# Last attention layer: probabilities turned by VectorE squares and transfers, unsplit value products, two score tiles

## What was changed

In the last layer the turns on TensorE and the splits of probabilities and values go. VectorE transposes 32 x 32 squares of each scaled tile, SyncE starts 16 transfers for each group of four tiles (one pair of heads) in two halves, and TensorE multiplies the moved halves with unsplit values, 64 columns wide, in quarters of eight products. Odd score tiles go to the two banks that held the turned probabilities. The values of a pair are read at steps 7 to 10 after its first tile, and the first output products take the pairs in another order. The other hunks rename helpers for the first layer.

```diff
-VALUE = (8, 10, 4)
-SCORES = (4, 2, 1)
+VALUE = (8, 10, 10)
+SCORES = (4, 2, 2)
-VALUE_AFTER = 9
+VALUE_AFTER = (0, 9, 7)
+OWN_EARLY = {24: ((0, 1, 2), (0, 1, 2, 3)), 25: ((3, 4, 5), (0, 1, 2, 3)), 28: ((0, 1, 2, 3, 4, 5), (4,))}
...
+            if kind == 2 and g % 2:
+                return ptb[:].rearrange("p a b -> p (a b)")
...
+            def own_steps(u):
+                for s in range(u.tiles + 4):
+                    if s % 2 == 0 and s // GROUP + 2 < KV[2]:
+                        weights(u, u.place("vk"[s % GROUP // 2], s // GROUP + 2))
+                    if s == GROUP:
+                        sp.wait_ge(S["xn_ready"], u.at("xn_ready", CH))
+                        sp.wait_ge(S["picked"], u.at("picked", QUARTERS + 1))
+                        for c in range(CH):
+                            sp.dma_start(wo_all[:, c], wo_in[u.layer, c]).then_inc(wo_in_all, 16)
+                    if s % GROUP == 1 and s > GROUP:
+                        for half in range(2):
+                            move(u, 2 * (s // GROUP - 1) + half)
...
-                    for b in range(BANKS[kind]):
...
-                        if kind == 2:
-                            pe.wait_ge(S["low_done"], u.at("low_done", 2 * g - 1 + b))
...
-                        for buf in (high, low):
...
-                            mm = pe.matmul(bank[:, 0, col + both[0] * P:col + (both[-1] + 1) * P],
-                                           value_split(kv // 2)[:, kt, kv % 2].rearrange("p a d -> p (a d)"), src,
-                                           start=first, stop=True, skip_group_check=True)
...
+                def own_values(half, e):
+                    n = half // 2
+                    if e == 0:
+                        name, count = moved_all(u, half)
+                        pe.wait_ge(S[name], count)
+                    if half % 2 == 0 and e == 0:
+                        pe.wait_ge(S["o_dve"], u.at("o_dve", 2 * n))
+                        pe.wait_ge(S["v_done"], u.at("v_done", 2 * n + 2))
+                    both = slice(half % 2 * SQUARES // 2, (half % 2 + 1) * SQUARES // 2)
+                    tiles = slice(e * 2 * SQUARE, (e + 1) * 2 * SQUARE)
+                    for kt in range(QT):
+                        side = kt % 2
+                        bank = value_bank(2, n)[side * D:(side + 1) * D, 0, :].rearrange("p (a c) -> p a c", a=SQUARES)
+                        mm = pe.matmul(bank[:, both, tiles], value_tile(2, n, kt, e), key_tile(half, kt)[:, :, tiles],
+                                       start=(kt < 2), stop=(kt >= QT - 2))
+                    if e:
                         mm.then_inc(S["value_ps"], 1)
...
-                    if kind == 2 and u.tiles <= s < u.tiles + 3:
+                    if kind == 2 and s in OWN_EARLY:
                         if s == u.tiles:
                             pe.wait_ge(wo_in_all, 16 * CH)
-                            pe.wait_ge(S["o_dve"], u.at("o_dve", HEADS - 2))
-                        for c in range(2 * (s - u.tiles), 2 * (s - u.tiles) + 2):
-                            own_products(c, range(CH - 1))
+                            pe.wait_ge(S["v_done"], u.at("v_done", 2 * PAIRS))
+                        chunks, pairs = OWN_EARLY[s]
+                        pe.wait_ge(S["o_dve"], u.at("o_dve", 2 * pairs[-1] + 2))
+                        for c in chunks:
+                            own_products(c, pairs)
...
-                    if 0 <= s - TURN[kind] < u.tiles:
-                        if kind == 1:
-                            flip(s - TURN[kind])
-                        elif kind == 2:
-                            low_parts(s - TURN[kind])
+                    if kind and 0 <= s - TURN[kind] < u.tiles:
+                        flip(s - TURN[kind])
```

More of the change, by code:

```diff
@@ L63 @@
 GROUP = 4
-GROUPS_OF = TILES[1] // GROUP
-HALVES_OF = 2 * GROUPS_OF
+HALVES_OF = (0, 2 * TILES[1] // GROUP, 2 * TILES[2] // GROUP)
 MOVES = SQUARES * SQUARES // 2
@@ L157 @@
     "value_ps": by_kind(*(TILES[k] // VALUE_STEP[k] for k in range(3))),
-    "flipped": by_kind(0, TILES[1], 0),
-    **{f"moved{i}": by_kind(0, 16 * MOVES * HALVES_OF // KEY_RING, 0) for i in range(KEY_RING)},
+    "flipped": by_kind(0, TILES[1], TILES[2]),
+    **{f"moved{i}": by_kind(*(16 * MOVES * h // KEY_RING for h in HALVES_OF)) for i in range(KEY_RING)},
 }
@@ L166 @@
     RAISED[name] = by_kind(*(times * n for n in KV))
-RAISED["v_high"] = by_kind(0, 0, 2 * KV[2])
 for name in ("score_ps", "max_done", "exp_done", "recip_done", "scaled"):
     RAISED[name] = by_kind(*TILES)
-for name in ("turned", "high_done"):
-    RAISED[name] = by_kind(*(TILES[k] * BANKS[k] for k in range(3)))
-RAISED["low_done"] = by_kind(0, 0, TILES[2] * BANKS[2])
+for name in ("turned", "copied"):
+    RAISED[name] = by_kind(TILES[0], 0, 0)
 AHEAD = {
@@ L178 @@
     "act": {"exp_done": 3},
-    "dve": {"low_done": 1},
 }
@@ L210, in filling, with outs_of @@
         return (n, j) if 0 <= s < self.tiles and n < KV[self.kind] else (None, None)
-    def out_of(self, s):
+    def outs_of(self, s):
         g = s - VALUE[self.kind]
-        if g < 0 or g >= self.tiles or g % OUT_TILES[self.kind] != OUT_TILES[self.kind] - 2:
-            return None
-        return g // OUT_TILES[self.kind]
+        if g < 0 or g >= self.tiles:
+            return ()
+        if self.kind == 2:
+            return (g // 2, g // 2 + 1) if g % GROUP == 0 else ()
+        return (g // OUT_TILES[self.kind],) if g % OUT_TILES[self.kind] == OUT_TILES[self.kind] - 2 else ()
     def set_at(self, s):
@@ L227, in quarter_at @@
     def quarter_at(self, s):
-        group, quarter = divmod(s - VALUE_AFTER, GROUP)
-        return (2 * group + quarter // 2, quarter % 2) if 0 <= group < GROUPS_OF else (None, None)
+        group, quarter = divmod(s - VALUE_AFTER[self.kind], GROUP)
+        return (2 * group + quarter // 2, quarter % 2) if 0 <= 2 * group < HALVES_OF[self.kind] else (None, None)
     def last_steps(self):
@@ L264, in build @@
             low = same.enter_context(nc.sbuf_tensor("low", [P, GROUP, TOK], F32R))
-            vop1 = same.enter_context(nc.sbuf_tensor("vop1", [P, QT, 2, 2, D], F32R))
-            sets = same.enter_context(nc.sbuf_tensor("sets", [P, 2, 2, HALF], F32R))
+            sets = same.enter_context(nc.sbuf_tensor("sets", [P, 4, 2, HALF], F32R))
             vt = same.enter_context(nc.sbuf_tensor("vt", [P, TOK], F32))
@@ L358, in out_half @@
         def out_half(kind, i, half, wide):
-            cols = value_bank(kind, i)[half * D:(half + 1) * D, 0, 0:wide]
-            return cols.rearrange("p (a t i) -> p a t i", a=SQUARES, t=GROUP) if kind == 1 else cols
+            if kind == 0:
+                return value_bank(kind, i)[half * D:(half + 1) * D, 0, 0:wide]
+            bank = value_bank(kind, i if kind == 1 else i // 2)[half * D:(half + 1) * D, 0, :]
+            tiles = slice(0, GROUP) if kind == 1 else slice(i % 2 * 2, i % 2 * 2 + 2)
+            return bank.rearrange("p (a t i) -> p a t i", a=SQUARES, t=GROUP)[:, :, tiles, :]
         def out_place(kind, e, n, at, wide):
             cols = x[e * D:(e + 1) * D, n, 0, at:at + wide]
-            return cols.rearrange("p (t a i) -> p a t i", t=GROUP, a=SQUARES) if kind == 1 else cols
+            return cols.rearrange("p (t a i) -> p a t i", a=SQUARES, i=SQUARE) if kind else cols
         def prob_of(kind, g, t):
@@ L369, in prob_of, with turned_cols, copy_of @@
             return flat[:, at:at + P * len(key_tiles(kind, t))]
[L371 to L385, removed]
+        def turned_cols(t):
+            first = key_place(0, t, key_tiles(0, t)[0])
+            return slice(first * P, (first + len(key_tiles(0, t))) * P)
+        def copy_of(g, cols):
+            at = (g % SPLITS) * SPLIT_COLS
+            return turns[:].rearrange("p a b -> p (a b)")[:, at + cols.start:at + cols.stop]
         def out_high(i):
@@ L422, in set_of, with vt_half, vt_tile, value_half @@
             return both[:, k % SET_RING[kind] * wide:(k % SET_RING[kind] + 1) * wide]
[L424 to L428, removed]
+        def vt_half(kind, n, h):
+            if kind == 2:
+                return x[:, 2 * h:2 * h + 2, 0, 3 * OWN:TOK]
+            whole = x[:, n - 2, 1, :] if kind == 1 and n >= 2 else vt[:]
+            return whole[:, h * HALF:(h + 1) * HALF].rearrange("p (a b) -> p a b", a=2)
+        def vt_tile(kind, n, t):
+            return vt_half(kind, n, t // 4)[:, t % 4 // 2, t % 2 * P:(t % 2 + 1) * P]
+        def value_half(kind, n, g):
+            if kind == 2 and n % 3 == 2:
+                return x[:, 2 * g:2 * g + 2, 0, 2 * OWN:3 * OWN]
+            slot = vals[:, n % (3 if kind == 2 else 2), 4 * g:4 * g + 4]
+            return slot.rearrange("p (a t) e d -> p a (t e d)", a=2)
+        def value_tile(kind, n, kt, e):
+            at = (kt % 2 * 2 + e) * D
+            return value_half(kind, n, kt // 4)[:, kt % 4 // 2, at:at + D]
         units = [Unit(layer) for layer in range(LAYERS)]
```

(129 more changed lines are left out.)

26 lines of the change are left out of this document (10 added, 16 removed).

## What the kernel has to compute

```python
x = x + _L3_conv_ref(_gn(x), w_qkv, b_qkv, w_proj, b_proj, rel_pos_h, rel_pos_w, 12)

qkv = x.reshape(N, HW, C) @ w_qkv + b_qkv            # HW 1024, C 768
attn = jnp.einsum('bqd,bkd->bqk', q, k) * scale      # 12 heads an image
attn = attn + bias_h[..., :, None] + bias_w[..., None, :]
attn = jax.nn.softmax(attn, axis=-1)
out = jnp.einsum('bqk,bkd->bqd', attn, v)
return out @ w_proj + b_proj
```

## Baseline

| what | value |
|---|---|
| median time | 1536.12 us |
| the profiled execution's own time | 1547.3 us |
| its span on the slowest core | 1545.4 us |
| TensorE busy | 1438.4 us (93%) |
| VectorE / ScalarE / GpSimd busy | 942.8 / 752.3 / 577.7 us |
| last layer, VectorE maximum of a score tile (L1433), mean | 1222 ns |
| last layer, GpSimd scaling of a tile (L1597), mean | 1127 ns |
| ring<-turns transfers of the dense layers, median to landing | 2.4 us, x768 |

### One profiled run, no edit

How to read it: one execution, slowest core, us unless ns; L and a number is a source line. 1 busy time by engine, 2 the same in 40 slices (tenths; PEclk the granted TensorE clock), 3 DMA queues, 4 the chain that set the end, 5 groups by cost and what they waited for, 6 DMA issues and landing times.

```text
span 1545.4 us, 20632 instructions; the slowest of 8 cores (1523.3 to 1545.4 us)
## 1 busy us (share of the span) xinstructions
PE 1438.4 (93%) x7452; PEld 1049.0 (68%) x7452; DVE 942.8 (61%) x1467; ACT 752.3 (49%) x1387; POOL 577.7 (37%) x554
## 2 busy tenths in 40 slices
PE   4899999999999999999889999999998889799998
PEld 3778777777576666665567776665664467688877
DVE  6314456362467777778936438888889737535553
ACT  2226678223864554545512456555555413355552
POOL 0135577112044444444511135454555412323321
PEclk9877889999999999999999999999999999799999
DMA  4510000422027567666763117777778742220000
GB/s 127 129 45 1 1 1 4 147 93 71 22 66 181 135 160 165 140 162 156 176 178 133 42 42 170 166 175 179 161 170 185 177 121 75 82 82 31 11 1 21
DMA packets 58068, 161.62 MB, mean 105 GB/s; under 512 B 15344, under 2 KB 16368, under 8 KB 57840
## 3 DMA queue, kind: packets, MB, share of 16 engines
q1 hardware_dynamic: 54816, 152.71, 40.0%
q10 hardware_dynamic: 3152, 7.61, 1.3%
HBM read 52.51 MB, written 7.08 MB: 39 GB/s over the span
## 4 chain that ended last, share of the span: by engine, by line
PE 75%; DVE 14%; POOL 4%; issue 3%; ACT 2%; DMA 1%; SPq 0%; DVEq 0%; ACTq 0%; POOLq 0%
PE pvb L881 5%; DVE negmax L1433 5%; PE scb L793 4%; PE scb L572 4%; PE scb L795 4%; PE scb L794 4%; PE scb L573 4%; PE scb L574 4%; PE pjb L572 4%; PE ptb L881 3%; PE scb L892 3%; PE ptb L572 3%; PE scb L894 3%; PE scb L896 3%; PE pjb L573 3%; PE pjb L574 3%
## 5 line engine op out<-in xcount | busy, mean ns | idle before, releaser
L1597 POOL TENSOR_SCALAR probs<-probs,rinv 128x1024 f32<-128x1024 f32 (+2 forms) x312 | 301.6, 968 | 458.7 <-DVE rinv L1438 458.3
L1433 DVE TENSOR_REDUCE negmax<-scb 128x1 f32<-128x1024 f32 (+2 forms) x312 | 313.1, 1004 | 254.1 <-PE scb L795 199.1
L1161 ACT ACTIVATE probs<-scb,negmax 128x1024 f32<-128x1024 f32 (+2 forms) x312 | 294.5, 944 | 305.0 <-DVE negmax L1433 304.5
L1554 POOL TENSOR_TENSOR wlow<-wraw,whigh 128x768 fp32r<-128x768 f32 x82 | 151.7, 1851 | 459.4 <-ACT whigh L989 459.3
L1466 DVE STREAM_TRANSPOSE turns<-probs 128x1024 f32<-128x1024 f32 x192 | 235.2, 1225 | 0.2
L793 PE MATMUL scb<-ma,sa 128*128 128x512 f32 (+2 forms) x272 | 113.8, 418 | 15.4 <-POOL sl L1590 10.4
L572 PE MATMUL scb<-xh,whigh 128*128 128x512 f32 x288 | 118.2, 410 | 10.5 <-POOL wlow L1554 7.0
L573 PE MATMUL scb<-xl,whigh 128*128 128x512 f32 x288 | 115.7, 402 | 0.0
L574 PE MATMUL scb<-xh,wlow 128*128 128x512 f32 x288 | 115.5, 401 | 0.0
L989 ACT ACTIVATE whigh<-wraw 128x768 fp32r<-128x768 f32 x82 | 68.9, 840 | 90.7 <-PE scb L896 68.6
L794 PE MATMUL scb<-ma,sl 128*128 128x512 f32 (+2 forms) x272 | 106.6, 392 | 0.0
(11 more groups left out here) (186 smaller groups left out, 2859.0 us busy)
## 6 DMA issues: line engine op xcount, KB each, us to landing
ring<-turns SPq DMA_DIRECT2D x768, 128.0 KB, 2.4
wraw<-wq_in SPq DMA_DIRECT2D x24, 384.0 KB, 4.5
wraw<-wk_in SPq DMA_DIRECT2D x20, 384.0 KB, 3.2
wraw<-wv_in SPq DMA_DIRECT2D x20, 384.0 KB, 3.2
wraw<-wo_in SPq DMA_DIRECT2D x18, 384.0 KB, 3.8
x_mid<-x ACTq DMA_DIRECT2D x12, 512.0 KB, 5.2
probs<-x_mid SPq DMA_DIRECT2D x12, 512.0 KB, 4.6
x<-xT_in SPq DMA_DIRECT2D x6, 512.0 KB, 11.1
```

Source lines behind the costliest of these rows:

```text
L1161: act.activation(prob_of(kind, g, t), score_of(kind, g, t), ACT.Exp, bias=negmax[:, g % COLS:g % COLS + 1], accum_out=rsum[:, g % COLS:g % ...
L1433: dve.tensor_reduce(negmax[:, g % COLS:g % COLS + 1], score_of(kind, g, t), AX.X, ALU.max, negate=True).then_inc(S["max_done"], 1)
L1554: pool.tensor_tensor(wlow[:, slot], wraw[:, slot], whigh[:, slot].bitcast(F32), ALU.subtract) \
L1597: pool.tensor_scalar(prob, prob, rinv[:, g % COLS:g % COLS + 1], 1.0, ALU.mult, ALU.mult) \
```

## Measured

Change in run time: -1.0%.

The changed kernel takes 1517.12 us (median of nine runs, 1515.84 to 1531.39) against 1535.21 us (nine runs of the kernel before): the ratio is 0.9895, 95% interval 0.9868 to 0.9921. That is 18 us faster, a little over half of the forecast 32 us, and outside the range of 1495 to 1515.

A forecast was written before the change was run, and what follows sets the result against it. TensorE was taken to set the last layer's pace: 22 us less of its work plus 12 us less drain idle time made 34 us, cut to 32 for slow restarts; 1536 became 1504 us, range 1495 to 1515.

The forecast's parts named there:

- less TensorE work: Last layer: 43 us of turns and split value products removed, 21 us of unsplit quarters added, net 22 us less.
- the drain: Last score tiles and all behind them: 8 to 10 us of idle time in place of 22, 12 us saved.
- the transfers have slack there: Last layer, steady state: transfers of squares have steps of slack, so they do not hold TensorE.
- the price of a value quarter: Last layer: eight unsplit products, 64 columns wide on alternate sides, take 0.86 us; 24 quarters take 21 us.
- The second score tile: Last four score tiles: with two score tiles VectorE sets them, near 2.9 us each against about 5.
- the rival: TensorE waits for transfers queued behind weight loads, some 6 us in each of six groups: about 1540 us; no separate chance.

## Afterwards

### Why the prediction was wrong

The direction and the place were right: TensorE sets the pace of the last layer while pairs are projected, and the time fell. The size was not. Forecast were 22 us less TensorE work and 12 us less idle time in the drain (the last score tiles and all behind them), cut to 32 us; the whole kernel fell by 18 us (1535.21 to 1517.12). The last layer alone, on the fastest core of each profile and from its first projection to the end, fell from 195.3 to 179.5 us; the other 2 us of the median are not in this layer on those cores, and no run shows where they are.

**The main cause of the gain** is the work that left TensorE while it was always busy. In 16 steps of the steady part (four pairs of heads, 30.1 us each before, where the forecast took a stretch of 29.1 us for one) TensorE was busy for 120.5 of 120.5 us before and for 106.0 of 106.1 us after: 14.5 of the layer's 15.8 us. The prices of the records give nearly the same: 16 turns of a tile's probabilities at 0.79 us and eight split value steps at 2.0 us go (28.6 us); 12 value quarters (eight unsplit products each) at 1.24 us come (14.9 us), net 13.8 us. With every value product made twice, this stretch grew by 10.6 us, by as much as the records themselves take. That the maximum, the exponential and the transfers have slack there was right.

**The step that was mis-sized: the price of a value quarter.** It was put at 0.86 us, from a row of the dense layer with eight records in 1.08 us, taken as eight products of 256 columns, so that eight of 128 columns should take about half. But an unsplit 32-bit product leaves two records. The row was four products of 256 columns, and the new quarter is eight of 128: the same columns, 16 records, 1.09 us, and 1.24 us with the starts and ends around it (a step with a quarter takes 6.69 us, and its 24 other products at 0.227 us take 5.45). For 24 quarters that is 30 us, not 21, and the net saving 13 us, not 22. An output product of 256 columns at full width likewise stands as two records 0.216 us apart, 0.43 us in all, against 0.12 us for the one record of a split product with as many columns. The Trainium skill, page "FP8 and Floating Point Precision", section "TensorE Precision Notes", states that true FP32 takes four passes through the array. The output products agree: an estimate from that figure, 4 times 256 columns at 2.4 GHz, is 0.427 us. The quarter's products, 64 columns wide on alternate sides, cost half of such an estimate: 0.11 us each for 128 columns.

**The second step that failed: the drain.** Forecast was 12 us less idle time there. From the score tile ahead of the last four to the end it took 49.0 us before and 48.5 us after. Two things went wrong:

- The same miscount made the idle time to be won too large. The 36 output products are 72 records, 15.6 us and not 7.9, so the old drain held some 34 us of work and 15 us of idle and slow time, not 26 and 22. Nor does the drain's work shrink: 12 quarters at 1.24 us stand for six turns and four split value steps (14.9 us for 12.7), so the new drain holds some 36 us of work and 12 to 13 us of idle and slow time, near 3 us less than the old one and not 12.
- The second score tile did a little more than was forecast for it: the last four score steps fell from 21.5 to 10.4 us, 2.6 us each where VectorE was expected to set 2.9, and TensorE, busy in all of them, set their pace. But all output products and a third of the value quarters lie behind the last score, and the first of them needs transfers that the shortened score steps had no time for. TensorE waited 4.29 us, then ran at the lower clock level for the next records, 2.8 us more, and the tail grew from 27.5 to 38.0 us. With one score tile put back, the score steps took 6.8 us more and the tail 6.1 us less: that much of the second tile's gain is handed back. With 12 of the 36 output products moved ahead of that wait, the tail took 34.0 us, and the granted clock stayed at 1.00.

The clock moved with the waits. Before, TensorE stood 3.05 and 1.92 us in the score steps and their mean granted clock was 0.84, in the tail behind the last score 1.00; after, it was 1.00 in the score steps and 0.91 in the tail, where the 4.29 us are. Behind that wait 32 records took 3.68 us, and 32 such records later on 1.97 us. The Trainium skill, page "TensorE: Matmul & The Clock Gate", section "What's actually happening", says that the throttled state is the default and that activity releases it, between 1.2 and 2.4 GHz. These records agree.

**Transfers.** That they would not hold the steady state was right, and the rival, TensorE waiting for them at every group of four tiles (1540 us), did not come: it never waited for them there. But their cost at the end was put at one landing of 2.4 us. It is eight starts by SyncE at near 0.59 us, and then a landing: 7.1 us from the last transposed tile to the quarter that reads it. With a quarter of the bytes in each, TensorE's wait fell only from 4.29 to 3.45 us.

### What to carry to other kernels

Before a price is taken from a record, divide its count by the number of products that the source makes: if an unsplit product is two records, half the columns and twice the products cost the same. And when a stage at the end is sped up, list what lies behind it and what that waits for: work that needs no transfer belongs ahead of the first wait, or the time won becomes waiting, and TensorE's clock may fall with it, as it did here. A tile that looks useful for the drain alone may be hiding another queue's delay in the steady part.

### What was not expected of the hardware

- The time that SyncE takes to start a transfer hardly followed its size: a median of 592 ns at 128 KB, 575 ns at a quarter of it. The Trainium skill, page "DMA: Bandwidth & Descriptors", section "Rules for kernel authors", says that starting transfers from several engines saves only the sequencer's issue time. Here eight starts make up 4.7 of the 7.1 us behind the last transposed tile, but no run shows what a second engine would give.
- With 64 columns of weights on alternate sides, a record of 128 moving columns costs 55 ns, while a record of 256 columns with full width costs 216 ns: a quarter of it, for half of the columns.
- A second score tile was worth 3.4 us or more in the steady part, as it hid a 6.1 us wait of ScalarE for weights that SyncE had queued behind the squares. Without it two of eight cores ran that part at a mean granted clock of 0.85 and 0.86 and took 9 to 14 us more than the other six. Their clock was 1.00 up to TensorE's wait of 2.9 and 3.8 us and 0.81 from 1398 us on, though TensorE never stopped again; waits of 2.8 to 3.4 us on the other six cost far less. That is one execution, and why these two stayed slow is open.
